# Two layers of cross-attention and mixture of experts: weights loaded one stage ahead, routing and row adds moved in the order of issue

**Profile.** The page is one execution under the profiler, slowest core; times in us unless marked ns, Lnnn a source line. Parts: engine busy times, 40 slices in busy tenths (PEclk is TensorE's granted clock), DMA queues, the critical chain, the costliest instruction groups (busy, mean ns, idle before and its releaser), DMA issues. The chain is left out here.

```text
span 1940.1 us, 27648 instructions
## 1 busy us (share of the span) xinstructions
PE 1739.8 (90%) x9014; PEld 1512.6 (78%) x9014; DVE 1152.2 (59%) x1761; ACT 862.8 (44%) x1393; POOL 789.2 (41%) x535
## 2 busy tenths in 40 slices
PE   7759999699989999966858999999869998999995
PEld 5547877599978999954637888888769997899995
DVE  2269996335428888843546555555433542888884
ACT  1233331223217999951233232323122322799994
POOL 0033432200245888840006353535220034688884
PEclk9979999799989999987989999999989999999998
DMA  8965541677873444438862313130067787244443
GB/s 273 298 216 172 190 166 66 211 269 251 253 261 68 80 77 80 85 44 287 245 191 89 121 38 124 37 115 27 22 224 265 249 260 253 66 77 81 84 78 44
DMA packets 196036, 292.76 MB, mean 151 GB/s; under 512 B 34978, under 2 KB 86818, under 8 KB 193570
## 3 DMA queue, kind: packets, MB, share of 16 engines
q1 hardware_dynamic: 125762, 200.81, 31.4%
q0 software_dynamic: 16480, 37.37, 10.6%
q10 hardware_dynamic: 53664, 52.97, 8.8%
HBM read 176.16 MB, written 115.45 MB: 150 GB/s over the span
## 5 line engine op out<-in xcount | busy, mean ns | idle before, releaser
L1701 POOL TENSOR_TENSOR m_gu_lo<-m_w_gu,m_gu_hi 128x704 fp32r<-128x704 f32 x164 | 286.9, 1750 | 345.2 <-ACT m_gu_hi L1432 344.8
L97 PE MATMUL m_gu_ps<-m_gu_hi,m_xT 128*128 128x352 f32 (+1 forms) x1136 | 382.4, 337 | 6.7 <-POOL m_gu_lo L1701 6.7
L98 PE MATMUL m_gu_ps<-m_gu_lo,m_xT 128*128 128x352 f32 (+1 forms) x1136 | 370.4, 326 | 0.0
L99 PE MATMUL m_gu_ps<-m_gu_hi,m_xT_lo 128*128 128x352 f32 (+1 forms) x1136 | 370.1, 326 | 0.0
L1432 ACT ACTIVATE m_gu_hi<-m_w_gu 128x704 fp32r (+1 forms) x328 | 259.0, 791 | 27.5 <-PE m_gu_ps L99 21.3
L1527 DVE TENSOR_TENSOR m_gu_lo<-m_w_gu,m_gu_hi 128x704 fp32r<-128x704 f32 x164 | 195.5, 1193 | 62.4 <-ACT m_gu_hi L1432 61.8
L97 PEld LDWEIGHTS m_gu_ps<-m_gu_hi,m_xT 128*128 128x128 f32 x1136 | 216.8, 191 | 13.0 <-issue 7.4
L98 PEld LDWEIGHTS m_gu_ps<-m_gu_lo,m_xT 128*128 128x128 f32 x1136 | 217.0, 191 | 5.5
L99 PEld LDWEIGHTS m_gu_ps<-m_gu_hi,m_xT_lo 128*128 128x128 f32 x1136 | 216.3, 190 | 0.0
L97 PE MATMUL m_y_ps<-m_d_hi,m_hT 128*128 128x512 f32 x426 | 168.9, 397 | 10.7 <-DVE m_hT_lo L1545 10.7
L98 PE MATMUL m_y_ps<-m_d_lo,m_hT 128*128 128x512 f32 x426 | 167.7, 394 | 0.0
(11 more groups left out here) (182 smaller groups left out, 3476.7 us busy)
## 6 DMA issues: line engine op xcount, KB each, us to landing
m_w_gu<-in_gu SPq DMA_DIRECT2D x18, 1408.0 KB, 7.6
m_src<-sorted_rows ACTq DMA_DIRECT2D x78, 256.0 KB, 3.5
v<-p_v_st SPq DMA_DIRECT2D x64, 256.0 KB, 4.2
a<-p_a_st ACTq DMA_DIRECT2D x64, 256.0 KB, 5.3
a_raw<-a SPq DMA_DIRECT2D x32, 512.0 KB, 6.3
v_raw<-v SPq DMA_DIRECT2D x32, 512.0 KB, 7.9
m_res<-x SPq DMA_DIRECT2D x64, 256.0 KB, 4.4
m_src<-xn ACTq DMA_DIRECT2D x60, 256.0 KB, 5.1
```

What stands on the lines that cost most here:

```text
L97: pe.matmul(out, hi_w, hi_x, start=start, stop=False)
L98: pe.matmul(out, hi_w, lo_x, start=False, stop=False)
L99: return pe.matmul(out, lo_w, hi_x, start=False, stop=stop)
L1701: pool.tensor_tensor(gu_lo[:, c, :, 0:F], raw_gu(e, c), gu_hi[:, c, :, 0:F].bitcast(F32), ALU.subtract).then_inc(s_gulo[0], 1)
```

**Timings so far.**

| | before |
|---|---|
| median of the runs, us | 1937.68 |
| profiled execution: its own time / its span, us | 1941.79 / 1940.1 |
| mean granted TensorE clock | 0.955 |
| PE / PEld busy, share of the span | 90% / 78% |
| DVE / ACT / POOL busy, share of the span | 59% / 44% / 41% |
| DMA moved, mean rate | 292.76 MB, 151 GB/s |

**Reference program.**

```python
x = x + cross_attention_0(layernorm(x), ctx, mask, Wq, Wk, Wv, Wo)          # 16 heads, 8 kv heads
x = x + moe_0(layernorm(x))
x = x + cross_attention_1(layernorm(x), ctx, mask, Wq, Wk, Wv, Wo, gq, gk)  # 16 kv heads, RMS-normed q, k
x = x + moe_1(layernorm(x))

def moe(x):                                     # 2048 tokens, F = 352, 8 experts, top 2
    w, idx = top_k(softmax(x @ gate.T), 2)
    y = sum_over_chosen(w * ((silu(x @ w1.T) * (x @ w2.T)) @ w3.T))
    return y + (silu(x @ sw1.T) * (x @ sw2.T)) @ sw3.T      # shared part, width 2 * F
```

**Modification.** Loads: the second preparation's context and first key and value weights, and `gq`, `gk`, go to fixed places in SBUF during the stages before it; the gate and three of the four chunks of the first shared weights of each feed-forward part are loaded during the attention before it, and the first product takes its chunks in the order 1, 2, 3, 0. In the first layer, batch 0 of `a` and `v` stays in SBUF. In the feed-forward parts the reset of the notes, the staging of rows, the reading of the notes and the load of the last expert are issued at earlier steps, the adds of a block come ahead of GpSimd's split of the weights, and the first layer's part no longer waits for its last add; the second layer's loads of `x` do. Cut to its core (tiles of attention are also laid out in other places):

```diff
+def load_group(sp, first, ctx_t, wk, wv, s_group):
+    cols = first[1].shape[2]
+    sp.dma_start(first[0][:], ctx_t.rearrange("(c p) n -> p c n", p=P)).then_inc(s_group[0], 16)
+    for to, of in zip(first[1:], (wk, wv)):
+        sp.dma_start(to[:], of.rearrange("(c p) n -> p c n", p=P)[:, :, 0:cols]).then_inc(s_group[1], 16)
 ...
 # prep
-            load_kv(0, 0)
+            if not loaded:
+                load_group(sp, first, ctx_t, wk, wv, s_group)
             load_qo(0, 0)
 ...
-                    for b in range(B):
+                    if kept is not None:
+                        sp.dma_start(kept[1][S:P, (g * HG + heads.start) // 2], v_st[0:S, par, 0, heads.start + 1]
+                                     ).then_inc(s_vstored[par], 16)
+                    for b in STORED:
 ...
+                    if kept is not None:
+                        h = g * HG + u
+                        act.activation(kept[0][:, :, h * S:(h + 1) * S], unit[:, :, 0], ACT.Copy)
+                    act.activation(a_st[:, par, :, STORED.start:, u * S:(u + 1) * S], unit[:, :, STORED.start:],
 ...
 # attend
+            if kept:
+                for i in range(PARTS):
+                    sp.sem_inc(s_araw[i], 16)
+                    sp.sem_inc(s_vraw[i], 16)
+            ahead(sp)
 ...
 # feed_forward
-STAGE_AT = {RANK_STEP + 3: (3, 4, 5), RANK_STEP + 4: (6,), RANK_STEP + 5: (7, 8), RANK_STEP + 6: (9, 10),
-            RANK_STEP + 7: (11, 12), RANK_STEP + 8: (13, 14), RANK_STEP + 9: (15,)}
-RESET_STEP, NOTE_STEP = NT, RANK_STEP + 10
+STAGE_AT = {RANK_STEP + 2: (3, 4), RANK_STEP + 3: (5, 6, 7), RANK_STEP + 4: (8, 9), RANK_STEP + 5: (10, 11, 12),
+            RANK_STEP + 6: (13, 14), RANK_STEP + 7: (15,)}
+RESET_STEP, NOTE_STEP = 4, RANK_STEP + 8
 ...
             load_rows(0)
-            for c in range(KC):
-                sp.dma_start(w_gu[:, FIRST_SLOT, c], gu[E][:, c]).then_inc(s_rawgu[c], 16)
-                if c == 0:
-                    sp.dma_start(gate_sb[:], gate_t.rearrange("(c p) e -> p c e", p=P)).then_inc(s_gatew, 16)
-                    load_rows(1)
+            load_rows(1)
+            sp.dma_start(w_gu[:, FIRST_SLOT, 0], gu[E][:, 0]).then_inc(s_rawgu, 16)
 ...
+            if ahead is not None:
+                for i in range(2):
+                    sp.wait_ge(s_gulo[i], 2 * (NT + 2))
+                ahead(sp)
 ...
-            gate_up(0, range(KC))
+            gate_up(0, START_ORDER)
 ...
+            gate_high()
+            for c in START_ORDER[:3]:
+                gu_high(0, c)
             rows_copy(0)
             load_rows(2)
+            gu_high(0, START_ORDER[3])
             rows_copy(1)
             load_rows(3)
-            gate_high()
-            for c in range(KC):
-                gu_high(0, c)
+            act.activation(warm[:], gate_sb[:, 0, 0:1], ACT.Silu)
 ...
             for k in range(MAX_BLOCKS):
-                gu_low(k + 2)
 ...
                 if k >= 3:
                     add_rows(k - 3)
+                gu_low(k + 2)
             for k in range(MAX_BLOCKS - 3, MAX_BLOCKS):
                 add_rows(k)
-            pool.wait_ge(s_add, 16 * MAX_BLOCKS)
+            if ahead is None:
+                pool.wait_ge(s_add, 16 * MAX_BLOCKS)
 ...
 # program, the loads of prep that serve the attention
                     def early(sp):
+                        if layer == 1:
+                            sp.wait_ge(s_add[0], 16 * MAX_BLOCKS)
 ...
+                    def ahead(sp):
+                        sp.dma_start(gate_sb[:], w("gate_t").rearrange("(c p) e -> p c e", p=P)).then_inc(s_gatew, 16)
+                        sp.dma_start(raw[:], w("gu")[E][:, 1:KC]).then_inc(s_first, 16)
```

More of the change, by code:

```diff
@@ L99, in matmul3, with prep @@
     return pe.matmul(out, lo_w, hi_x, start=False, stop=stop)
-def prep(nc, tag, kv_heads, ctx_t, wk, wv, wq_t, wo, gq, gk, mask, a_d, v_d, early):
-    normed = gq is not None
+PREP_SIZE = 4 * CC * (BS + 2 * HG * DH)
+SBUF_END = 229344
+PREP_AT = SBUF_END - 4 * E * KC * 2 * F
+def load_group(sp, first, ctx_t, wk, wv, s_group):
[3 more added lines that the diff above has]
+        sp.dma_start(to[:], of.rearrange("(c p) n -> p c n", p=P)[:, :, 0:cols]).then_inc(s_group[1], 16)
+def prep(nc, tag, kv_heads, ctx_t, wk, wv, wq_t, wo, gq, gk, mask, a_d, v_d, early, gk_pair, first, s_group,
+         loaded, kept=None):
+    normed = mask is None
     rep = H // kv_heads
@@ L110, in prep @@
         sb, ps, sem = names(ctx, nc, tag)
-        ctx_sb = sb("ctx", [P, CC, BS])
-        wk_sb = sb("wk", [P, 2, CC, cols])
-        wv_sb = sb("wv", [P, 2, CC, cols])
+        ctx_sb = first[0]
+        wk_sb = [first[1], sb("wk", [P, CC, cols])]
+        wv_sb = [first[2], sb("wv", [P, CC, cols])]
         wq_sb = sb("wq", [P, 2, HG, D])
@@ L117, in prep @@
         vT = sb("vT", [P, 2, GK, BS])
+        skip = PREP_AT + PREP_SIZE - nc.sbuf_base
+        assert PREP_SIZE <= skip
+        sb("skip", [P, skip // 4])
         a_st = sb("a_st", [P, 2, KC, B, HG * S])
@@ L122, in prep @@
         if normed:
[L123 to L124 removed]
+            gq_sb, gk_sb = gk_pair
             g_sb = sb("g", [P, 1])
@@ L132, in prep @@
         unit_ps = ps("unit_ps", [P, 2, 1024])
-        s_ctx = sem("ctx")
-        s_small = sem("small")
-        s_wkv = [sem(f"wkv{i}") for i in range(2)]
+        s_ctx, s_small = s_group[0], s_group[2]
+        s_wkv = [s_group[1], sem("wkv1")]
         s_wqo = [sem(f"wqo{i}") for i in range(2)]
@@ L156, in prep @@
         STORES = 16 * B * 2
+        STORED = range(0 if kept is None else 1, B)
+        A_STORES = 16 * len(STORED) * 2
         wk_v = wk.rearrange("(c p) n -> p c n", p=P)
@@ L331, in _ @@
                 dve.memset(eps[:], EPS)
-            dve.wait_ge(s_small, 32)
+            if mask is not None:
+                dve.wait_ge(s_small, 32)
             if mask is not None:
@@ L365, in v_copies @@
                     dve.wait_ge(s_vunit, HG * g + u + 1)
+                    if kept is not None and u % 2 == 0:
+                        dve.tensor_scalar(kept[1][0:S, (g * HG + u) // 2], unit_ps[0:S, 0, 0:D], maskcol[0:S, 0:1],
+                                          None, ALU.mult)
                     dve.tensor_tensor(v_st[:, par, :, u, :], unit_ps[:, 0, :].rearrange("p (a n) -> p a n", a=2),
@@ L393, in _ @@
                                    ).then_inc(s_small, 16)
-            else:
-                pool.dma_start(gq_sb[:], gq.rearrange("(d o) -> d o", o=1)).then_inc(s_small, 16)
-                pool.dma_start(gk_sb[:], gk.rearrange("(d o) -> d o", o=1)).then_inc(s_small, 16)
+                for to, of in zip(gk_pair, (gq, gk)):
+                    pool.dma_start(to[:], of.rearrange("(d o) -> d o", o=1)).then_inc(s_group[3], 16)
+                pool.wait_ge(s_group[3], 32)
 def moments(dve, sem, count, x, stats, mv, carrier):
@@ L425, in wq_staged, with attend @@
     return (a_raw, v_raw)[n // 2][:, n % 2 * KC * 512:(n % 2 + 1) * KC * 512].rearrange("p (c n) -> p c n", c=KC)
-def attend(nc, tag, x, s_x, a_raw, v_raw, s_wqraw, x_in, x_out, xn_out, a_d, v_d, mask, ident, s_ident,
-           zero_rows=None):
+def attend(nc, tag, x, s_x, a_raw, v_raw, s_wqraw, x_in, x_out, xn_out, a_d, v_d, mask, ident, s_ident, y2,
+           zero_rows=None, kept=False, ahead=None):
     normed = s_wqraw is not None
@@ L452, in attend @@
         z = sb("z", [P, H, S])
-        p_sb = sb("p", [P, H, S])
+        p_sb = z
+        z_flat = z[:].rearrange("p h s -> p (h s)")
         total = sb("total", [P, H])
@@ L841, in add_output @@
                 dve.wait_ge(s_store, 16 * (t + 1))
-                dve.tensor_tensor(y[:], x[:, j, :], o_ps[:], ALU.add).then_inc(s_y, 1)
+                dve.tensor_tensor(y, x[:, j, :], o_ps[:], ALU.add).then_inc(s_y, 1)
             def result_norm(t):
                 dve.wait_ge(s_y, t + 2)
-                moments(dve, s_ln2, 3 * t, y[:], stats[:], mv2[:], carrier[:])
+                moments(dve, s_ln2, 3 * t, y, stats[:], mv2[:], carrier[:])
                 dve.wait_ge(s_rstd2, t + 1)
                 dve.wait_ge(s_keep, 16 * (t + 1))
-                dve.tensor_scalar(xn2[:], y[:], mv2[:, 0:1], rstd2[:, 0:1], ALU.subtract, ALU.mult).then_inc(
+                dve.tensor_scalar(xn2, y, mv2[:, 0:1], rstd2[:, 0:1], ALU.subtract, ALU.mult).then_inc(
                     s_xn2, 1)
@@ L884, in _ @@
             if mask is not None:
-                dve.memset(one_f[:], 1.0).then_inc(s_bias, 1)
-                dve.memset(bias_f[:], 0.0).then_inc(s_bias, 1)
+                dve.memset(one_f, 1.0).then_inc(s_bias, 1)
+                dve.memset(bias_f, 0.0).then_inc(s_bias, 1)
                 dve.wait_ge(s_mask, 16)
-                dve.tensor_copy(maskf[:].rearrange("o b s -> o (b s)"), mask_u8[:]).then_inc(s_bias, 1)
+                dve.tensor_copy(maskf, mask_u8[:]).then_inc(s_bias, 1)
                 dve.wait_ge(s_bias, 3)
-                dve.tensor_copy(ones[:], one_f[:]).then_inc(s_bias, 1)
```

(85 more changed lines are left out.)

51 lines of the change are left out of this document (23 added, 28 removed).

**Forecast.** TensorE was taken to set the pace inside the stages, with gains only at stage borders and waits for sorted rows. Gains of 16 + 5 + 14 + 8 + 5 = 48 us gave 1890 us, range 1872 to 1912.

**Effect.** New time over old: 1.0211, so slower.

The changed kernel takes 1979.07 us (median of four runs, 1970.90 to 1996.28) against 1938.32 us before (four runs, 1937.20 to 1940.07). The ratio is 1.0211, with a 95% interval of 1.016 to 1.0262: slower, by 1.6 to 2.6%, where 48 us less had been forecast.

What follows compares the result with a forecast made beforehand.

Steps and rivals of the forecast that it cites:

- the order of the adds: End of the kernel: the last add comes some 5 us earlier, about one add and its wait.
- The way to the other side that was named: Sorted blocks: a waiting add delays GpSimd's split 1.5 us in each of 39 blocks, costing 117 us; slower had 0.05.
- The other way that was named: Feed-forward parts: in-order SyncE blocks on earlier scatters, holding back stores and residual loads; no size; slower overall had 0.05.
- The border of the first feed-forward part and the second preparation: Between these stages: no wait for the last add's landing, adds ahead of the split, weights already there; 16 us won.
- Both halves of 8 us: Same border: some 8 us from the add's wait and order, another 8 us from weights already there.
- The starts of the feed-forward parts: First product's wait for weights and table loading before the first Silu: 4 us won each part, 8 in all.
- The stalls at the scatters: Middle of each feed-forward part: scatter chain starts about 8 us earlier, some 7 us back each, 14 in all.
- Batch 0 of the attention's folded weights kept in SBUF: First attention: its load is saved, but splits remain and the preparation gains copies; 5 us won.

**Why the prediction was wrong.**

The forecast was 1890 us, from 48 us of gains at the stages' borders and at the scatters; 1979 were measured. The main cause is one line moved: in the loop over the sorted blocks, GpSimd issues the add of a finished block ahead of its split of a coming block's weights. With the old order put back and nothing else, the changed kernel took 1907.1 us; with the new order and nothing else, the kernel before took 2024.4 us, where it takes 1939.5.

- The step that failed. The sum of the forecast booked the order of the adds as a gain only, the last add coming some 5 us earlier, and put its cost inside the sorted blocks at nothing. At the end of the kernel 3.9 us of the gain came. But the same order holds for 39 blocks in each part, and there the changed kernel lost 36.7 and 48.9 us, 85.7 us in all and 1.13 us a step.
- How it costs. The add that now stands in front of the split belongs to the block just finished. In a step of the trace GpSimd waits 1.84 us for its result, issues the add, and then finds the inputs of both of its splits ready; it runs them back to back for 3.93 us. VectorE's own split, which reads two inputs from SBUF, gets in only after both: 3.79 us where it takes 0.93 otherwise. TensorE then waits for VectorE's next work, and the step takes 8.47 us instead of 6.65. In each part 18 such splits of VectorE go this way in 38 steps, nearly every second step.
- The clock adds to it. TensorE's stops account for 63.6 of the 85.7 us. In the second feed-forward part its own work also took 17.1 us longer, at a granted clock of 0.95 where it was 0.99 before; in the first, at 0.99, it took 5.1 us longer. The kernel before with the new order alone also has one stretch at 0.95 (305.9 us) and one at 0.99 (291.4 us).
- What shows that it is VectorE held out, and not GpSimd's lateness. With the second input of VectorE's splits taken from PSUM (a comparison in place of the subtraction, so that the low parts of these weights are left out of the sum), and everything of GpSimd's left as changed, the split took 0.89 us in the midst of GpSimd's two, and the kernel 1900.2 us.
- The way to the other side that was named, an add that holds up GpSimd's split by 1.5 us in each block, lay near; slower had a chance of 5%. It had the wrong wait (for the add before, where it is for the block's result) and not VectorE, through which the loss comes. The rows to suspect it were in the trace of the kernel before: in the block looked at, GpSimd idled 0.65 us between its splits and VectorE's split ran in that gap, which a delay of GpSimd by a microsecond could close. The other way that was named, SyncE held up by scatters issued at earlier steps, did not come: the steps with the scatters became shorter.
- The border of the first feed-forward part and the second preparation: 16 us forecast, 15.0 measured. Both halves of 8 us were about right: with the weights in place the first product comes 0.3 us after the preparation's first load instead of 8.1, and the other 7.2 us lie ahead of that load. With the old order of adds this border took 19.7 us instead of 16.4, so some 3 us of them belong to the order.
- The starts of the feed-forward parts (weights loaded ahead, the table of Silu loaded before it is needed): 4 us each forecast, 8.5 and 4.8 measured.
- The stalls at the scatters, where sorted rows are awaited: 7 us each forecast from an earlier start of the chain of scatters, 3.3 and 6.7 measured. The reset of the notes left the chain and the chain starts about 7 us earlier (its first staged row is noted 130.7 us after step 0 in the second part, 137.8 before), but scatters and reloads still take turns, and 4.2 and 2.0 us of standstill are left. The figure is loose: in the three other kernels measured that carry the earlier start, the same steps gave back 2.5 to 7.1 us.
- Batch 0 of the attention's folded weights kept in SBUF: 5 us forecast, 0.3 measured up to the first feed-forward part. The load is no longer waited for, but the first scores of the attention start at 114.84 us, where they started at 115.32. VectorE's work ahead of them grew instead: its operation on the rows (`t_xn`) takes 2.56 us where it took 0.55, and runs beside GpSimd's splits of `a`. Whether that is the same contention was not tried.

With the order put back, the gains leave a kernel of 1907.1 us, 32 us faster than before.

What stays open: the changed kernel's runs spread over 25 us and those of the kernel before with the new order over 30 us, where the others keep within some 11. In the trace of the changed kernel some stretches go in steps of 8.5 and 6.7 us by turns, at full clock, and others, as around 1760 us, in steps of 8.8 and 8.3, with times at 1.2 GHz in them. The runs agree with this: from the fastest of the changed kernel (1970.9 us) to the slowest (1996.28 us) the mean granted clock falls from 0.965 to 0.954. Why the clock fell in one stretch and hardly in the other, with as much idle time of TensorE in both, is not shown.

**What to carry to other kernels.**

An engine's slack is not free time when it shares a way to SBUF with another: a gap of 0.65 us between two operations of GpSimd was what VectorE lived on, and closing it cost 1.1 us a step, the lower clock included. Before an instruction is moved ahead in an engine's queue, ask what it waits for at the new place, and what falls together once everything behind it is late. Where VectorE and GpSimd must work side by side, one input of VectorE's operation in PSUM took it out of GpSimd's way.

**What was not expected of the hardware.**

- A VectorE operation that had begun during one GpSimd operation was let through only after the next one too, when the two followed without a gap: 3.79 us for one that takes 0.93, ended 0.77 us behind the second. In the kernel before, where GpSimd's two splits always lay at least 0.36 us apart, no such operation of VectorE took over 1.62 us.
- The same contention met other operations as soon as the first was spared: with GpSimd made to wait for VectorE's split, three splits of the down weights took 3.80 us instead of 1.88, and the kernel 1978.6 us, as long as without the wait. So a gap was not enough to win the time back.
- With one input in SBUF and one in PSUM, VectorE's operation of the same shape took 0.89 us beside two gapless GpSimd operations that read SBUF.
- In two like stretches with stops of TensorE the granted clock fell in one only: with 34.8 us of idle time the granted clock stayed at 0.99 and TensorE's work took 259.7 us, with 35.1 us it was 0.95 and the same work took 271.4 us.
